# Order of the first edge groups of a graph layer, and the engine of the weights' low halves

## The diff under test

ScalarE now waits for `edge` alone and no longer for the range table before its first one-hots. TensorE waits for no range table before its first group. VectorE makes the first group's one-hots before the rest of the range table and the second group's behind it. ScalarE makes the high half of the first weight before the square root of the first norm, and that of the second behind the first `normalise`, as before. The four subtractions that make the weights' low halves go from VectorE to GpSimd. Three small constants of VectorE and a wait for the vectors' DMAs move to later places. The kernel's sizes and what it computes stay.

```diff
@@ gpsimd, behind its constants
+            for k, (a, hi_, lo_) in enumerate(((ws, ws_hi, ws_lo), (wn, wn_hi, wn_lo))):
+                for c in range(0, DC, 2):
+                    pool.wait_ge(s_sh, 2 * k + c // 2 + 1)
+                    g.tensor_tensor(out=flat(lo_[:, c:c + 2, :]), in0=flat(a[:, c:c + 2, :]),
+                                    in1=flat(hi_[:, c:c + 2, :]).bitcast(F32), op=ALU.subtract).then_inc(s_sl, 1)
@@ tensor
             def count_more():
+                pe.wait_ge(s_win, 1)
...
-            pe.wait_ge(s_win, 1)
             for g in range(NG):
@@ scalar
-            act.wait_ge(s_win, 1)
+            act.wait_ge(s_edge, 1)
             act.wait_ge(s_cst, 3)
             distance(0)
             for g in range(3):
                 distance(g + 1)
                 low_hot(g)
+            def gnn_high(k):
+                act.wait_ge((s_w, s_wn)[k], 16)
+                for c in range(0, DC, 2):
+                    A.activation(flat((ws_hi, wn_hi)[k][:, c:c + 2, :]), flat((ws, wn)[k][:, c:c + 2, :]), ACT.Copy
+                                 ).then_inc(s_sh, 1)
+
+            gnn_high(0)
             act.wait_ge(s_var, 1)
             A.activation(sd[:, :], ve[:, :], ACT.Sqrt).then_inc(s_sqrt, 1)
             act.wait_ge(s_ln, 1)
             normalise(0)
-            for k, (a, b) in enumerate(((ws, ws_hi), (wn, wn_hi))):
-                act.wait_ge((s_w, s_wn)[k], 16)
-                for c in range(0, DC, 2):
-                    A.activation(flat(b[:, c:c + 2, :]), flat(a[:, c:c + 2, :]), ACT.Copy).then_inc(s_sh, 1)
+            gnn_high(1)
@@ vector, from the edges' places on
-            own.mark(V.tensor_copy(edge[:, :], ps[0:EP, 6, 0:3 * ET]))
+            V.tensor_copy(edge[:, :], ps[0:EP, 6, 0:3 * ET]).then_inc(s_edge, 1)
...
+            dve.wait_ge(s_at, 2)
+            V.scalar_tensor_tensor(out=place_f[:, :], in0=away[:, :], scalar=float(WIN), in1=place_f[:, :],
+                                   op0=ALU.is_lt, op1=ALU.mult).then_inc(s_at, 1)
...
+            dve.wait_ge(s_at, 3)
+            for b in range(2):
+                places(0, b)
+            own.wait()
+            dve.wait_ge(s_cst, 13)
+            own.mark(V.tensor_tensor_scan(wtab_f[:, 2, :], zrow1[:, 0:NW], wtab_f[:, 1, :], 0.0, ALU.add, ALU.add))
...
+            V.tensor_copy(wtab[:, :, :], wtab_f[:, :, :]).then_inc(s_win, 1)
+            for b in range(2):
+                places(1, b)
+            dve.wait_ge(s_win, 1)
             first = [first_node(n) for n in range(4)]
-            for g in range(2):
-                for b in range(2):
-                    places(g, b)
...
-            own.mark(V.tensor_scalar(valid[:, :], tok_f[:, :], float(N), None, ALU.is_lt))
-            own.wait()
-            own.mark(V.tensor_scalar(vm1[:, :], valid[:, :], 1.0, None, ALU.subtract))
-            own.mark(V.tensor_scalar(minus1_f[:, :], tok1_f[:, :], -1.0, None, ALU.mult))
-
-            dve.wait_ge(s_vec, 48)
             for g in range(2):
                 for b in range(2):
                     add_half(g, b)
                     next_places(g + 2, b)
-            for k, (a, hi_, lo_) in enumerate(((ws, ws_hi, ws_lo), (wn, wn_hi, wn_lo))):
-                for c in range(0, DC, 2):
-                    dve.wait_ge(s_sh, 2 * k + c // 2 + 1)
-                    V.tensor_tensor(flat(lo_[:, c:c + 2, :]), flat(a[:, c:c + 2, :]), flat(hi_[:, c:c + 2, :]).bitcast(F32),
-                                    ALU.subtract).then_inc(s_sl, 1)
```

More of the change, by code:

```diff
@@ L320, in gnn_moe @@
         s_win = sem("windows_known")
+        s_edge, s_at = sem("edges_in_rows"), sem("places_known_of_edges")
         s_w0, s_w0b = sem("windows_begin"), sem("windows_spread")
@@ L441, in _, with flat @@
             g = nc.gpsimd
+            def flat(a):
+                return a.rearrange("p a n -> p (a n)")
             g.memset(zero_f[:, :], 0.0).then_inc(s_zc, 1)
@@ L1189, in _, with ends_of @@
             dve.wait_ge(s_eT, 1)
[L1190 to L1196, removed]
+            def ends_of(j, op):
+                return V.tensor_reduce(wrow[0:1, j, :], ps[0:1, 7, j * ET:(j + 1) * ET].rearrange("p (g t) -> p g t", t=WT),
+                                       AX.X, op)
@@ L1197, in _ @@
+            ends_of(0, ALU.min).then_inc(s_w0, 1)
+            own.mark(ends_of(1, ALU.max))
             dve.wait_ge(s_w0, 1)
+            own.mark(V.tensor_copy(wtab_f[:, 0, :], wrow[:, 0, :]))
             own.wait()
-            own.mark(V.tensor_copy(wtab_f[:, 0, :], wrow[:, 0, :]))
             own.mark(V.tensor_tensor(wrow[:, 1, :], wrow[:, 1, :], wrow[:, 0, :], ALU.subtract))
             dve.wait_ge(s_eT, 2)
-            own.mark(V.tensor_copy(edge[:, :], ps[0:EP, 6, 0:3 * ET]))
+            V.tensor_copy(edge[:, :], ps[0:EP, 6, 0:3 * ET]).then_inc(s_edge, 1)
@@ L1204, in _ @@
             own.wait()
             own.mark(V.tensor_scalar(wint[:, :], wrow[:, 1, :], 1639.0, None, ALU.mult))
+            dve.wait_ge(s_edge, 1)
             dve.wait_ge(s_w0b, 1)
[L1207 to L1210, removed]
+            V.tensor_tensor(away[:, :].rearrange("p (g t) -> p g t", t=WT),
+                            edge[:, 2 * ET:3 * ET].rearrange("p (g t) -> p g t", t=WT),
+                            ps[0:EP, 5, 0:NW].rearrange("p (g a) -> p g a", a=1).broadcast_to([EP, NW, WT]),
+                            ALU.subtract).then_inc(s_at, 1)
@@ L1211, in _ @@
             own.wait()
             own.mark(V.tensor_single_scalar(wint[:, :], wint[:, :], 16, ALU.arith_shift_right))
-            own.mark(V.tensor_tensor(place_f[:, :], away[:, :], edge[:, ET:2 * ET], ALU.add))
+            dve.wait_ge(s_at, 1)
+            V.tensor_tensor(place_f[:, :], away[:, :], edge[:, ET:2 * ET], ALU.add).then_inc(s_at, 1)
+            dve.wait_ge(s_at, 2)
+            V.scalar_tensor_tensor(out=place_f[:, :], in0=away[:, :], scalar=float(WIN), in1=place_f[:, :],
+                                   op0=ALU.is_lt, op1=ALU.mult).then_inc(s_at, 1)
@@ L1214, in _ @@
             own.wait()
-            own.mark(V.scalar_tensor_tensor(out=place_f[:, :], in0=away[:, :], scalar=float(WIN), in1=place_f[:, :],
-                                            op0=ALU.is_lt, op1=ALU.mult))
             own.mark(V.tensor_copy(wtab_f[:, 1, :], wint[:, :]))
-            own.wait()
[L1219 to L1226, removed]
             def places(g, b):
@@ L1290, in keep_self @@
                 dve.wait_ge(s_self, w + 1)
+                if w == 0:
+                    dve.wait_ge(s_vec, 48)
                 V.tensor_tensor(flat(t_t[:, bass.ds(w, 1), :]), ps[:, 5, :], bias_b[:, :], ALU.add).then_inc(s_selfc, 1)
@@ L1306, in z_low @@
                                 ALU.subtract).then_inc(s_zl, 1)
+            dve.wait_ge(s_cst, 3)
+            dve.wait_ge(s_at, 3)
[4 more added lines that the diff above has]
+            own.mark(V.tensor_tensor_scan(wtab_f[:, 2, :], zrow1[:, 0:NW], wtab_f[:, 1, :], 0.0, ALU.add, ALU.add))
+            own.wait()
+            own.mark(V.tensor_copy(wtab_f[:, 3, :], wtab_f[:, 2, :]))
+            own.mark(V.tensor_tensor(wtab_f[:, 2, :], wtab_f[:, 2, :], wtab_f[:, 1, :], ALU.subtract))
+            own.wait()
+            V.tensor_copy(wtab[:, :, :], wtab_f[:, :, :]).then_inc(s_win, 1)
+            for b in range(2):
+                places(1, b)
+            dve.wait_ge(s_win, 1)
             first = [first_node(n) for n in range(4)]
-            for g in range(2):
-                for b in range(2):
-                    places(g, b)
             dve.wait_ge(s_x, 32)
@@ L1377, in _ @@
                 V.tensor_tensor(csum[:, :], csum_i[:, :], counts[:, NT - 1, 0:NPAD], ALU.add).then_inc(s_sum, 1)
+            own.mark(V.tensor_scalar(valid[:, :], tok_f[:, :], float(N), None, ALU.is_lt))
+            own.wait()
+            own.mark(V.tensor_scalar(vm1[:, :], valid[:, :], 1.0, None, ALU.subtract))
+            own.mark(V.tensor_scalar(minus1_f[:, :], tok1_f[:, :], -1.0, None, ALU.mult))
             dve.wait_ge(s_deg, 1)
```

## What the kernel has to compute

```python
deg = maximum(segment_sum(ones(20000), dst, 1250), 1.0)
def gnn(x):                       # x: 1250 x 512, layer-normed
    neigh_mean = segment_sum(x[src], dst, 1250) / deg[:, None]
    h = x @ W_self.T + neigh_mean @ W_neigh.T + bias
    return layernorm(h) * gamma + beta
x = x + gnn(layernorm(x))
y = layernorm(x)
shared = (silu(y @ shared_gate.T) * (y @ shared_up.T)) @ shared_down.T / 2   # summed over 2
p, e = top_k(softmax(y @ router.T + router_bias), 6)                # p divided by its sum
sparse = sum over the 6 experts, up to 234 tokens each: p * (silu(y @ g.T) * (y @ u.T)) @ d.T
out = x + shared + sparse
```

## Where the time went without the edit

| | before |
|---|---|
| median of 3 runs | 808.63 us |
| profiled execution, its own time | 809.35 us |
| its span | 807.6 us |
| PE busy | 726.7 us (90%) |
| DVE busy | 621.1 us (77%) |
| ACT busy | 550.7 us (68%) |
| POOL busy | 298.2 us (37%) |
| mean granted TensorE clock | 0.981 |

### Profiler output for the unedited kernel

One profiled execution on the slowest core, in us unless ns is written; L12 is line 12 of the kernel. 1 busy time (PEld: TensorE's weight loads), 2 busy tenths in 40 slices (PEclk: granted clock), 3 DMA queues, 4 the chain that ended last, 5 costly groups with the idle time before them and its releaser, 6 DMA issues.

```text
span 807.6 us, 15345 instructions
## 1 busy us (share of the span) xinstructions
PE 726.7 (90%) x3559; PEld 577.1 (71%) x3560; DVE 621.1 (77%) x1354; ACT 550.7 (68%) x978; POOL 298.2 (37%) x207
## 2 busy tenths in 40 slices
PE   2599989988999999999999999999999999999960
PEld 1266657877777777777778888777888778888740
DVE  6999996888888884778787766978866886877820
ACT  7889964555446675678776766877867876877730
POOL 2000000000000003266676856767565666756330
PEclk9999999999999999999999999999999999999995
DMA  8000029111136003589999998999889998999536
GB/s 294 1 1 2 1 38 242 60 53 53 53 128 264 28 27 91 196 248 336 331 351 295 299 282 224 275 296 371 288 237 248 291 358 260 280 294 293 146 40 130
DMA packets 56291, 155.50 MB, mean 193 GB/s; under 512 B 12943, under 2 KB 13071, under 8 KB 55408
## 3 DMA queue, kind: packets, MB, share of 16 engines
q1 hardware_dynamic: 34224, 117.94, 40.0%
q0 software_dynamic: 22016, 37.00, 22.5%
HBM read 141.39 MB, written 35.10 MB: 219 GB/s over the span
## 4 chain that ended last, share of the span: by engine, by line
PE 53%; issue 19%; DVE 13%; DMA 6%; ACT 3%; DVEq 1%; POOL 1%; POOLq 0%; ACTq 0%
PE ps L793 37%; PE ps L613 10%; DMA xs<-beta 4%; DVE w_lo L1615 3%; PE ps L786 3%; DMA xn<-t_rows,tokidx 2%; PE ps L806 2%; DVE st L1386 1%; ACT w_hi L1072 1%; PE ps L661 1%; DVE xs L1413 1%; DVE zone L1410 1%; DVEq L102 1%; PE ps L601 1%; DVE zone L1406 1%
## 5 line engine op out<-in xcount | busy, mean ns | idle before, releaser
L1615 DVE TENSOR_TENSOR w_lo<-wbufs,w_hi 128x1024 fp32r<-128x1024 f32 x192 | 229.1, 1220 | 6.2 <-ACT w_hi L1072 2.3
L487 POOL DMA_INDIRECT xn<-t_rows,tokidx x91 | 132.8, 1459 | 253.8 <-DVE tokidx L1556 197.0
L1072 ACT ACTIVATE w_hi<-wbufs 128x1024 fp32r<-128x1024 f32 x192 | 190.4, 1075 | 2.3 <-PE ps L613 1.7
L793 PE MATMUL ps<-w_hi,xt_hi 128*128 128x512 f32 x364 | 148.5, 408 | 11.0 <-DVE w_lo L1615 10.3
L793 PE MATMUL ps<-w_hi,xt_lo 128*128 128x512 f32 x364 | 142.3, 391 | 0.0
L793 PE MATMUL ps<-w_lo,xt_hi 128*128 128x512 f32 x364 | 142.2, 391 | 0.0
L491 POOL DMA_INDIRECT out<-t_t,tokidx x49 | 86.8, 1771 | 66.0 <-ACT t_t L1093 42.3
L1093 ACT ACTIVATE t_t<-ps,kept 128x512 f32<-128x512 f32 x91 | 62.6, 688 | 64.8 <-PE ps L793 64.3
L1621 DVE TENSOR_TENSOR xt_lo<-ps,xt_hi 128x512 fp32r<-128x512 f32 x91 | 62.0, 688 | 54.2 <-ACT xt_hi L1077 54.0
L491 POOL DMA_INDIRECT odd_sums<-t_t,tokidx x42 | 71.6, 1704 | 58.7 <-issue 43.3
L793 PEld LDWEIGHTS ps<-w_hi,xt_hi 128*128 128x128 f32 x364 | 68.4, 188 | 29.7 <-DVE w_lo L1615 13.5
(11 more groups left out here) (236 smaller groups left out, 1334.6 us busy)
## 6 DMA issues: line engine op xcount, KB each, us to landing
wbufs<-expert_w SPq DMA_DIRECT2D x64, 1536.0 KB, 10.4
xs<-beta POOLq DMA_DIRECT2D x1, 2560.0 KB, 28.9
t_rows<-zone SPq DMA_DIRECT2D x10, 256.0 KB, 2.0
out<-xs SPq DMA_DIRECT2D x10, 256.0 KB, 2.4
odd_sums<-xs SPq DMA_DIRECT2D x10, 256.0 KB, 2.0
out<-odd_sums POOLq DMA_DIRECT2D x1, 2560.0 KB, 15.3
xs<-x SPq DMA_DIRECT2D x1, 2304.0 KB
zone<-shared_gu SPq DMA_DIRECT2D x1, 2048.0 KB, 12.8
```

What stands on the lines that cost most here:

```text
L487: g.indirect_dma_start(gx[h][e % U], None, t_dram, listed(e, h), bounds_check=N - 1, oob_is_err=False).then_inc(done, 16)
L793: m = T.matmul(ps[:, bank, :], a[i][:, c, :], b[j][:, column + c * D:column + (c + 1) * D], start=(c == 0 and p == 0), stop=(c == chunks - ...
L1072: A.activation(w_hi[s % 2][:, cols], wbuf[s][:, cols], ACT.Copy).then_inc(e_wh, 1)
L1615: V.tensor_tensor(w_lo[s % 2][:, cols], wbuf[s][:, cols], w_hi[s % 2][:, cols].bitcast(F32), ALU.subtract).then_inc(e_wd if part == 2 else ...
```

## On the chip

The kernel needs nearly the same time, 0.3% less.

The changed kernel takes 806.31 us, the median of 20 runs (804.57 to 807.91), against 808.77 us for the kernel before in 20 runs of its own (807.75 to 810.54). The ratio is 0.997 with a 95% interval of 0.9962 to 0.9977: 2.4 us faster, 1.9 to 3.1.

A forecast was written before the change was run, and what follows sets the result against it. VectorE was taken to set the pace while edges are counted. The gain was 4.7 + 0.7 - 0.6 = 4.8 us, less 0.2 us for shared access to memory, giving 804.0 us, range 801.8 to 806.3.

The forecast's parts named there:

- 4.7 us of subtractions: Head of the edge counting: taking the four subtractions off VectorE moves all behind them 4.7 us earlier.
- shared access to memory: GpSimd working beside the other engines: 0.2 us taken off the gain.
- its way to a slower time: Second weight's pieces over 6 us each on GpSimd, VectorE slowed, first projection 3 us late: about 811 us; slower 0.04.
- The price of GpSimd's work: Head: unknown; at twice VectorE's 1.2 us a piece, second weight's low half ready at about 30 us, just in time.
- The reading of the head: From 28.2 to 32.7 us subtractions fill VectorE, TensorE works 1.52 of 4.5 us; first projection moves to near 31 us.
- Reading the range table under one-hots and dropping three constants: Before the first counts: brings them some 0.7 us forward, an estimate.
- The 0.6 us for waiting on ScalarE's one-hots: Head: ScalarE's later one-hots come only 2.5 to 3 us earlier, so 0.6 us is taken off, an estimate.

## Looking back

### Why the prediction was half right

**The direction and the place were right, the sum was twice too large.** It was forecast that the kernel would take 804.0 us, 4.6 to 4.8 us less than 808.6, because VectorE sets the pace while the edges are counted and is rid of 4.7 us of subtractions at the head of that stretch. Measured were 806.31 us, at the upper edge of the range that was given (801.8 to 806.3) and just outside it, and a gain of 2.4 us (1.9 to 3.1).

**The main cause: GpSimd's subtractions hold up VectorE's one-hots.** The forecast took 0.2 us off for shared access to memory. That is the step that failed. It had named a slowing of VectorE too, but only in its way to a slower time and only together with pieces of over 6 us; the pieces took 2.36 us, and VectorE was held up all the same. In the changed kernel's trace, from 24.48 to 29.16 us, while GpSimd makes the second weight's low half, two pairs of one-hots take 2.70 and 2.15 us in place of 0.55 each, the longest single one 2465 ns against a median of 319. That is 3.75 us of VectorE's time, given back out of the 4.7 that it had gained. With the subtractions left out and all else of the change kept, the kernel took 801.73 us, 6.4 us less than the kernel before (5.3 to 7.5); the change as made gained 2.4 in its own comparison, so what GpSimd's subtractions cost is about 4.0 us, against 0.2 forecast. With the first weight's subtractions left on GpSimd and the second's back on VectorE no one-hot was long (median 320 ns, longest 327), and the gain was 4.4 us (3.3 to 5.5). With the move to GpSimd alone in the old kernel, all 9.3 us of GpSimd's work lay beside one-hots, and the kernel became 3.2 us slower (2.1 to 4.3).

**What is held up is one kind of instruction.** The additions of counts, which read PSUM, keep their 0.56 us while GpSimd subtracts, and the statistics of the float32 rows keep 0.68 us. The one-hots read a 16-bit row in SBUF and write a 16-bit row there. The Trainium skill's page "SBUF — State Buffer", in its section "SBUF: two separate sides", says that VectorE and GpSimd share one pair of ports as an exclusive lock, that a VectorE operation in a two-port performance mode needs it, and that the loser waits for the whole instruction. The traces agree with the last point: GpSimd's pieces keep 2.36 us with and without one-hots beside them, and with the move alone made in the old kernel the four one-hots beside the four pieces took 2.39, 2.40, 1.92 and 2.40 us, about one for each piece. That it is the ports and not another shared part, and that the one-hots run in such a mode, is argued from the page; the runs show who waits for whom and how long.

**The price of GpSimd's work was right.** GpSimd was taken at twice VectorE's 1.2 us a piece, with the second weight's low half ready at about 30 us, just in time; it came out as 2.36 us a piece and 29.16 us, before the first projection at 33.51 us. It was the duration that was checked against its deadline, and not what runs beside it.

**The reading of the head was right, its terms were small.** Reading the range table under one-hots and dropping three constants was put at 0.7 us. The first addition of counts starts at 22.63 us in place of 24.10, 1.5 us earlier; 1.16 of it is there when the statistics begin (14.05 against 15.21 us), since the values of the range table are now read while the second group's one-hots run: the table ends at 10.53 us before and at 11.26 us after the change, 2.8 us pass in both until what stands behind the reading starts, and only after the change do one-hots lie in these 2.8 us. With the subtractions back on VectorE these reorderings alone gave 1.5 us. The 0.6 us for waiting on ScalarE's one-hots came out as 0.24 us: without the subtractions VectorE waited for ScalarE once, for the copy of turned rows that ScalarE makes behind its one-hots. So the terms of the head, 0.7 less 0.6, were 0.1 us in the forecast and 1.5 us when measured. That this hid part of the missed hold-up, and brought the time close to the range, is luck.

**The ledger.** At the first projection: 1.46 us from the reorderings and 4.71 from the moved subtractions, less 3.75 of hold-up, make 2.4 us; 2.2 are seen (33.51 against 35.74 us), and 2.4 in the time. Without the hold-up the sum is 6.2 us; with the subtractions left out the first projection started 5.6 us earlier than before and the time fell by 6.4.

**What stays open.** The traces of before and after lie 3.4 us apart at beta's addition, 1.2 us more than at the first projection. From the first projection to beta's addition the trace of the kernel before has 77.9 us and those of the five other kernels 76.3 to 77.0; the old kernel with nothing changed but the engine of the subtractions has 76.8. So the reorderings alone do not explain the 1.2 us. They go together with the start of the first projection, where the matmuls took 0.63 us each at first and 0.39 later, while the granted clock reads 1.00 throughout: the long ones last 2.3 us in the changed kernel and about 4 us before. With one trace of each kernel it can't be told whether the kernel before always does this or did it in this run; the medians side with the smaller distance.

The trace of the kernel before held the sign. It has VectorE's pairs of one-hots at 0.55 us all through the counting, but for the one beside GpSimd's only piece of work in that stretch, the issue of beta's addition at 113.68 us:

```profile
113.01 0.55 DVE L1231 TENSOR_SCALAR zone<-iota_h,zone 125x400 bf16<-125x400 f16 x2
113.48 0.57 DVE L1236 TENSOR_TENSOR counts<-ps,counts 128x400 f32 x1
113.96 1.01 DVE L1231 TENSOR_SCALAR zone<-iota_h,zone 125x400 bf16<-125x400 f16 x2
114.89 0.56 DVE L1236 TENSOR_TENSOR counts<-ps,counts 128x400 f32 x1
115.37 0.54 DVE L1231 TENSOR_SCALAR zone<-iota_h,zone 125x400 bf16<-125x400 f16 x2
```

1.01 us in place of 0.55. A comparison of the same instruction with and without the other engine at work would have shown that the move costs VectorE time, though not how much: the issue takes 1.92 us and cost 0.46, a subtraction of 2.36 us cost about 1.9.

### What to carry to other kernels

Before work goes from VectorE to GpSimd, look at what VectorE does in that stretch: beside statistics of float32 rows and additions that read PSUM the move cost VectorE nothing, beside one-hots, comparisons from one 16-bit SBUF row into another, each piece of 2.36 us on GpSimd cost VectorE about 1.9. Other instructions were not tried. With the same reorderings around it, moving only the half of the work that falls beside the harmless kind gained 4.4 us here and moving all of it 2.4; moving all of it without them lost 3.2. A busy engine is no proof of work: held-up instructions read as busy time, so count instructions per stretch.

### What the runs showed of the hardware

- A one-hot of 125x400, float16 to bf16, took 0.32 us alone and up to 2.46 us while GpSimd subtracted; GpSimd's pieces of 128x1024 in float32 took 2.36 us in either case, VectorE's 1.22 us. So the wait is one-sided here.
- A pair of one-hots beside GpSimd's issue of a DMA took 1.01 us before the change and 1.03 us after it, in place of 0.55.
- From the end of the range table to the first instruction behind VectorE's reading of four values from it 2.79 to 2.81 us passed in all six kernels traced. Before the change VectorE did nothing in them; after it four one-hots ran in them and 1.86 us stayed idle. Two of the traces put that idle time down to the DMA of the rows, but it is the same in those that do not.
